# A sequential scan of small matrices, rearranged into moments, one product per step, and outputs taken eight steps at a time

## What was changed

The step is written as W' = (1 - c K'K) W + c K'V. TensorE first makes K'K and K'V of all 64 steps (`moments`), from rows that GpSimd copies and keys that ScalarE masks into two fixed pairs of tiles, a tile of 128 tokens (8 steps) at a time. VectorE and ScalarE make `carry` (1 - c K'K) and `gain` (c K'V) of them. A step of the scan is then one product of `carry_now` with the state on TensorE and one addition of `gain` on VectorE. The 8 states of a tile are kept, ScalarE widens them, and `z` of these 8 steps is made in the next pass (`outputs`), between that pass's steps; ScalarE and VectorE mask it out of PSUM straight into its tile. GpSimd fills `carry_now` and `keys_now`. On TensorE moments and steps are hardware loops. The rows' DMA, the zero fills of the rows, and the round trip of `z` through DRAM are gone. The values and the norm share banks 2 and 3, the keys and their turned form banks 0 and 1. Cut to its core:

```diff
...
-        norm = Norm(core, ctx, "ttt", sem, X, keep_xt=False, order=ORDER)
+        norm = Norm(core, ctx, "ttt", sem, X, keep_xt=False, order=ORDER, banks=(2, 3))
...
-        step_keys = [sb(f"step_keys{i}", [P, BATCH, DK, MB]) for i in range(2)]
...
+        kept = sb("rows", [P, 2 * TILES * D])
+        rows = kept[:, :].rearrange("p (b i h c m) -> p b i h c m", b=BATCH, i=PARTS, h=DK, c=2)
+        z = kept[:, 0:TILES * D].rearrange("p (t d) -> p t d", d=D)
+        rows_now = [sb(f"rows_now{i}", [P, BATCH, DK, 2, P]) for i in range(2)]
+        masked = [sb(f"masked{i}", [P, 2, BATCH, DK, P]) for i in range(2)]
...
+        minus = sb("minus", [P, 2])
+        plus = sb("plus", [P, 2])
+        carry = sb("carry", [P, PARTS, PER_TILE * NBG, PAIR])
+        carry_now = sb("carry_now", [P, PER_TILE * NBG, PAIR])
+        gain = sb("gain", [P, PARTS, PER_TILE * NBG, DH0])
+        state = sb("state", [P, PER_TILE, NBG, DH0])
+        wide_state = sb("wide_state", [P, NBG, PER_TILE, PAIR])
...
-                    sp.wait_ge(z_kept[b], PER_PART * (part + 1) + 1)
-                    for h in range(DK):
-                        sp.dma_start(z_by_step[b, h][:, steps, :], rows[of_step(b, h), steps, P:]).then_inc(z_stored, 16)
-                sp.wait_ge(z_stored, 16 * NBG * (part + 1))
-                sp.dma_start(z[:, BATCH * part:BATCH * (part + 1), :], z_by_tile[part]).then_inc(z_in, 16)
...
                                              norm.xg[:, k, j * P:(j + 1) * P], w[:, k, :],
                                              start=(k == 0), stop=(k == DK - 1))
                     last.then_inc(done, 1)
+            def turn(n):
                 if n + 1 < GROUPS:
-                    norm.tensor(pe, n + 1, norm.banks_read(n))
+                    norm.tensor(pe, n + 1, [(values_out, n + 1)])
                 pe.wait_ge(keys_rotated, n + 1)
-                if n:
-                    pe.wait_ge(keys_done, n)
                 for h in range(DK):
                     for j in range(GT):
-                        last = pe.transpose(B[2 + h][:, j * P:(j + 1) * P], rows_out[n % 2][:, DK * j + h, 0, :],
+                        last = pe.transpose(B[h][:, j * P:(j + 1) * P], of_group(n)[:, DK * j + h, 0, :],
                                             core.ident[:, :])
                 last.then_inc(keys_turned, 1)
-            def step(t, par):
-                pe.wait_ge(step_in, t + 1)
-                for b in range(BATCH):
-                    pe.wait_ge(state_done[b], t + 1)
-                    pe.wait_ge(z_kept[b], t + 1)
+            def moments(i, par):
+                pe.wait_ge(rows_in, i + 1)
+                pe.wait_ge(masked_done, 2 * i + 2)
+                for half in range(2):
+                    pe.wait_ge(carried, 2 * i + half + 1)
                     pe.sem_inc(begun, 1)
-                    for h in range(DK):
-                        for q in range(QUADS):
-                            last = pe.matmul(B[4 + q][of_step(b, h), 0:PAIR], step_keys[par][quad(q), b, h, :],
-                                             state[quad(q), DK * b + h, :], start=True, stop=True)
+                    for b in range(BATCH):
+                        for m in range(2):
+                            for h in range(DK):
+                                at = 2 * P * b + P * m + 2 * PAIR * h
+                                for r in (2 * half, 2 * half + 1):
+                                    for q in range(QUADS):
+                                        last = pe.matmul(B[4 + r][quad(q), at:at + 2 * PAIR],
+                                                         masked[par][quad(r), m, b, h, quad(q)],
+                                                         rows_now[par][quad(r), b, h, :, quad(q)], start=True, stop=True)
+                    last.then_inc(moments_mm, 1)
+            def part(i):
+                for t in range(PER_TILE):
+                    if t % 4 == 0:
+                        pe.wait_ge(carry_in, 2 * i + t // 4 + 1)
+                    for b in range(BATCH):
+                        pe.wait_ge(state_done[b], PER_TILE * i + t + 1)
+                        pe.sem_inc(begun, 1)
+                        for h in range(DK):
+                            for q in range(QUADS):
+                                last = pe.matmul(B[b][quad(q), DH0 * h:DH0 * h + DH0], carry_now[quad(q), at_step(t, b) + h, :],
+                                                 state[quad(q), t, DK * b + h, :], start=True, stop=True)
+                        last.then_inc(step_mm[b], 1)
+                    if 2 <= t <= 5:
+                        outputs(i, (t - 2) // DK, (t - 2) % DK)
+            def outputs(i, b, h):
+                if h == 0:
+                    pe.wait_ge(widened[b], 2 * i + 2)
+                    if b == 0:
+                        pe.wait_ge(keys_in, i + 1)
+                        pe.wait_ge(z_done, i + 1)
+                    pe.sem_inc(begun, 1)
+                at = 2 * PAIR * (DK * b + h)
+                for r in range(QUADS):
+                    for q in range(QUADS):
+                        last = pe.matmul(B[4 + q][quad(r), at:at + 2 * PAIR], keys_now[quad(q), h, b, quad(r)],
+                                         wide_state[quad(q), DK * b + h, 2 * r:2 * r + 2, :], start=True, stop=True)
+                if h == DK - 1:
                     last.then_inc(z_mm[b], 1)
-                for b in range(BATCH):
-                    pe.wait_ge(error_done[b], t + 1)
-                    pe.sem_inc(begun, 1)
-                    for h in range(DK):
-                        for q in range(QUADS):
-                            last = pe.matmul(B[DK * b + h][quad(q), 0:PAIR],
-                                             step_rows[par][of_step(b, h), PAIR * q:PAIR * (q + 1)],
-                                             error[of_step(b, h), q, :], start=False, stop=True, skip_group_check=True)
-                    last.then_inc(change_mm[b], 1)
...
-            with pe.Fori(0, STEPS0 // 2) as i:
-                step(2 * i, 0)
-                step(2 * i + 1, 1)
+            pe.wait_ge(carried, 2 * PARTS + 2)
+            with pe.Fori(0, PARTS) as i:
+                part(i)
             for b in range(BATCH):
-                pe.wait_ge(z_kept[b], STEPS0 + 1)
-                pe.wait_ge(state_done[b], STEPS0 + 1)
+                for h in range(DK):
+                    outputs(PARTS, b, h)
+            pe.wait_ge(z_done, PARTS + 2)
...
+            def mask_keys(i):
+                act.wait_ge(keys_rotated, 2 * (i // GT) + 2)
+                if i >= 2:
+                    act.wait_ge(moments_mm, 2 * (i - 1))
+                for m in range(2):
+                    act.mul(masked[i % 2][:, m, :, :, :], rows[:, :, i, :, 0, :], mask[:, DH0 * m:DH0 * m + 1]
+                            ).then_inc(masked_done, 1)
+            def gains(i):
+                for half in range(2):
+                    act.wait_ge(moments_mm, 2 * i + half + 1)
+                    act.mul(gain[:, i, of_round(half), :], of_moments[:, of_round(half), 1, of_head(0)], plus[:, 0:1]
+                            ).then_inc(gain_half, 1)
+            def widen(i, half):
+                for b in range(BATCH):
+                    act.wait_ge(state_done[b], PER_TILE * i + 4 * half + 4)
+                    if half == 0:
+                        act.wait_ge(z_mm[b], i + 1)
+                    for hd in range(2):
+                        last = act.mul(wide_state[:, of_batch(b), of_half(half), of_head(hd)],
+                                       state[:, of_half(half), of_batch(b), :].rearrange("p t h d -> p h t d"),
+                                       mask[:, DH0 * hd:DH0 * hd + 1])
+                    last.then_inc(widened[b], 1)
+            def outputs(i):
+                for b in range(BATCH):
+                    act.wait_ge(z_mm[b], i + 2)
+                act.mul(z[:, BATCH * i:BATCH * i + BATCH, :].rearrange("p b (h q n) -> p (b h) q n", h=DK, q=QUADS),
+                        of_z[:, 0, :, :, :], mask[:, 0:1]).then_inc(z_half, 1)
...
-            act.copy(rows[:, :, 0:P], core.zero[:, 0:1, 0:P].to_broadcast([P, STEPS0, P])).then_inc(rows_zeroed, 1)
...
+                turned(n)
             act.wait_ge(out_weights_in, 80)
+            act.wait_ge(factors, 3)
+            mask_keys(0)
+            mask_keys(1)
+            for i in range(PARTS):
+                gains(i)
+                if i + 2 < PARTS:
+                    mask_keys(i + 2)
+            for i in range(PARTS):
+                widen(i, 0)
+                if i:
+                    outputs(i - 1)
+                widen(i, 1)
+            outputs(PARTS - 1)
...
+            def carries(i, half):
+                pool.wait_ge(carried, 2 * i + half + 3)
+                if i:
+                    for b in range(BATCH):
+                        pool.wait_ge(step_mm[b], PER_TILE * (i - 1) + 4 * half + 4)
```

(161 more changed lines are left out.)

96 lines of the change are left out of this document (20 added, 76 removed).

## What the kernel has to compute

```python
k = (x @ Wk.T).reshape(B, S, H, Dh).transpose(0, 2, 1, 3)   # then rotated by position
v = (x @ Wv.T).reshape(B, S, H, Dh).transpose(0, 2, 1, 3)
W0 = jnp.broadcast_to(jnp.eye(Dh, dtype=x.dtype), (B, H, Dh, Dh))
inv_n = 2.0 / (MB * Dh)
def step(W, kv):
    kc, vc = kv
    z = jnp.einsum('bhsd,bhde->bhse', kc, W)
    grad = jnp.einsum('bhsd,bhse->bhde', kc, (z - vc) * inv_n)
    return (W - LR * grad, z)
_, zs = lax.scan(step, W0, (k_c, v_c))                      # 64 steps of 16 tokens
...
out = (out - mu) * lax.rsqrt(var + LN_EPS) * ln_gamma + ln_beta
return out @ Wo.T
```

## Baseline

| | |
|---|---|
| median of 3 runs | 2752.18 us |
| lowest, highest | 2747.77, 2755.88 us |
| the profiled execution's own time | 2757.16 us |
| its span in the trace | 2755.4 us |
| TensorE busy | 2365.6 us (86%) |
| VectorE busy | 1892.6 us (69%) |
| ScalarE busy | 1619.6 us (59%) |
| GpSimd busy | 1307.4 us (47%) |
| this stage's first and last work | about 164 and 377 us |
| its steps | 220.9 to 337.0 us |

### Profiler output for the unedited kernel

One profiled execution on the slowest core, in us unless ns is written; L12 is line 12 of the kernel. 1 busy time (PEld: TensorE's weight loads), 2 busy tenths in 40 slices (PEclk: granted clock), 3 DMA queues, 4 the chain that ended last, 5 costly groups with the idle time before them and its releaser, 6 DMA issues. The chain is left out here.

```text
span 2755.4 us, 53212 instructions
## 1 busy us (share of the span) xinstructions
PE 2365.6 (86%) x17192; PEld 2048.6 (74%) x17192; DVE 1892.6 (69%) x3680; ACT 1619.6 (59%) x3145; POOL 1307.4 (47%) x1189
## 2 busy tenths in 40 slices
PE   6977669776999995489999999999999774999994
PEld 5865458644999995478888887888788542999994
DVE  5555546463788886568876885888588462888885
ACT  4325434252788884167765775777577352788884
POOL 0010000067578886155553553555355076678785
PEclk9985579787999998699999999999999887999997
DMA  8523100222788886191000000000000023788786
GB/s 319 186 42 59 38 1 1 62 94 105 200 207 201 203 207 153 35 393 39 0 1 0 0 1 1 0 0 1 1 0 0 19 93 116 200 209 201 199 209 170
DMA packets 195801, 273.24 MB, mean 99 GB/s; under 512 B 52288, under 2 KB 138112, under 8 KB 195584
## 3 DMA queue, kind: packets, MB, share of 16 engines
q1 hardware_dynamic: 131200, 221.18, 25.9%
q0 software_dynamic: 64512, 50.96, 9.5%
HBM read 153.22 MB, written 139.59 MB: 106 GB/s over the span
## 5 line engine op out<-in xcount | busy, mean ns | idle before, releaser
L2135 DVE TENSOR_REDUCE att_bias<-low 128x1 f32<-128x1024 f32 x256 | 312.0, 1219 | 179.7 <-PE low L1921 179.6
L2062 ACT CAST att_turned_hi<-high 128x512 fp32r<-128x512 f32 x512 | 275.3, 589 | 254.8 <-PE high L1931 247.0
L1407 POOL DMA_INDIRECT moe_a_sum<-moe_a_e_y,moe_a_e_row x192 | 306.0, 1594 | 92.7 <-issue 67.4
L1407 POOL DMA_INDIRECT moe_b_sum<-moe_b_e_y,moe_b_e_row x192 | 303.6, 1581 | 93.4 <-issue 70.5
L2176 DVE TENSOR_TENSOR att_turned_lo<-high,att_turned_hi 128x512 fp32r<-128x512 f32 x512 | 326.7, 679 | 1.7 <-ACT att_turned_hi L2062 1.7
L2105 POOL TENSOR_TENSOR att_raw<-att_raw,att_cos 128x512 f32<-128x512 f32 x64 | 81.9, 1280 | 483.9 <-ACT att_raw L2037 483.9
L2041 ACT ACTIVATE att_probs<-low,att_bias 128x1024 f32<-128x1024 f32 x256 | 288.7, 1128 | 16.7 <-DVE att_bias L2135 16.7
L1931 PE MATMUL high<-ident,att_probs 128*128 128x128 f32 x2048 | 266.9, 273 | 0.1
L1931 PEld LDWEIGHTS high<-ident,att_probs 128*128 128x128 f32 x2048 | 237.5, 141 | 38.0 <-issue 0.8
L1942 PE MATMUL high<-att_turned_hi,mla_latent 128*128 128x512 f32 x512 | 217.5, 425 | 1.1 <-DVE att_turned_lo L2176 1.1
L1921 PE MATMUL low<-mla_keys_hi,att_query_hi 128*128 128x512 f32 x512 | 206.7, 404 | 10.0 <-POOL att_query_lo L2109 5.3
(11 more groups left out here) (445 smaller groups left out, 6878.2 us busy)
## 6 DMA issues: line engine op xcount, KB each, us to landing
slots_x<-zero SPq DMA_DIRECT2D x128, 390.0 KB, 5.3
moe_a_e_x<-slots_x SPq DMA_DIRECT2D x64, 390.0 KB, 4.5
moe_b_e_x<-slots_x SPq DMA_DIRECT2D x64, 390.0 KB, 4.7
moe_a_e_w<-in_l_gate_up SPq DMA_DIRECT2D x64, 368.0 KB
moe_b_e_w<-in_l_gate_up SPq DMA_DIRECT2D x64, 368.0 KB, 4.9
moe_a_e_rows<-in_l_down SPq DMA_DIRECT2D x64, 128.0 KB
moe_b_e_rows<-in_l_down SPq DMA_DIRECT2D x64, 128.0 KB
moe_a_e_rows<-in_l_down SPq DMA_DIRECT2D x128, 48.0 KB
```

What stands on the lines that cost most here:

```text
L1407: pool.indirect_dma_start(out=core.sums[name][par], out_offset=bass.IndirectOffsetOnAxis(ap=row[par][:, j:j + 1], axis=0), in_=y[par][:, j ...
L2062: act.copy(turned_hi[par][:, 4 * q:4 * q + 4, j * P:(j + 1) * P], B[4 + q][:, :].rearrange("p (c k) -> p c k", k=P)).then_inc(hi_done[q], 1)
L2135: dve.tensor_reduce(bias[:, j % 2:j % 2 + 1], core.scores[j % 2][:, :], AX, ALU.max, negate=True).then_inc(bias_done, 1)
```

## Measured

Faster: a run takes 0.52% less time than it did.

The changed kernel takes 2739.47 us, the median of 6 runs (2733.95 to 2742.24), against 2753.49 us for the kernel before (6 runs, 2747.77 to 2756.84): a ratio of 0.9948, with a 95% interval of 0.9936 to 0.996, so 14.0 us less. The profiled execution took 2733.95 us, its span 2732.1 us.

What follows compares the result with a forecast made beforehand. The prediction took the scan to be bound by a chain of alternating TensorE and VectorE operations, not an engine's work. Its terms, -49 + 44 + 5 + 0, summed to about 0, with 2 or 3 us given back: 2749 us, between 2726 and 2775.

Steps and rivals of the forecast that it cites:

- The chain halves, the scan takes about 68 us, 49 less: Scan stage: one burst and one VectorE addition remain per step, so the scan takes about 68 us instead of 117.
- The predicted step of 0.75 us: Scan: one step as 0.15 + 0.41 + 0.19, about 0.75 us, so 48 us for 64 steps.
- TensorE's output matmuls: Scan: output matmuls of the tile before stretch four steps of eight, some 1.5 us a tile.
- VectorE's output operations: Scan: VectorE's four output operations add 1.1 us a tile.
- The moments cost 41 us at 20 ns an instruction, and 3 more around them: Before the scan: 2048 new matmul instructions at 20 ns, 41 us, plus 3 us for masking and the last carries.
- The projection gets about 5 us longer, net: Projection: turns wait for values and keys copied from the same banks, ScalarE's 7.03 us fill goes; about 5 us longer net.
- The last outputs take 6 us where the wait for the DMA of z took 5.5: End of the scan: the last outputs, 6 us, replace the 5.50 us wait for the DMA of z.
- TensorE left at the full clock gives back 2 or 3 us in the output projection: Before the output projection: a TensorE left at the full clock gives back 2 or 3 us.
- The strongest way to the other side: Moments at clock 0.50, 27 ns each, 55 us; outputs stretch the scan by 6; 2772 us. Chance of slower: 0.32.
- The sum, about 0, with 2749 us: Whole kernel: -49 + 44 + 5 + 0, about 0, predicted as 2749 us.

## Afterwards

### Why the time fell, and where the prediction was right or wrong

The main cause of the 14.0 us is the shorter chain of the scan. Each of its 64 steps had two bursts of TensorE and two operations of VectorE one behind the other and now has one of each: from the first product to the last state it takes 64.9 us instead of 117.7, 52.8 us less, as the two traces show. With each step's burst and addition run twice in a row the scan took 120 us and the kernel 2795.6 us, above the 2756.15 us of the kernel before beside it, so it is the length of the chain that counts. The new work that stands ahead of the scan, products of keys with keys and values for all steps, takes back 38.7 us. The remaining 2 us of the stage come from its start, its end and the output projection.

Point by point, the steps of the prediction:

- *The chain halves, the scan takes about 68 us, 49 less.* Right: 64.9 us, 52.8 less. The total is nearer than its terms, which missed in both directions. The predicted step of 0.75 us measured 0.80. TensorE's output matmuls were put at 1.5 us a pass, 12 in all; without them the kernel took 2732.92 us, 6.6 less, and a later pass was only 0.3 us shorter. VectorE's output operations were put at 1.1 us a pass, and the first pass that has them takes 7.59 us against 7.11, 0.5 more. And a term was missing: the first pass took 12.1 us against 7.1 to 7.6 for the others.
- *The moments cost 41 us at 20 ns an instruction, and 3 more around them.* The kind was right; the size was 38.7 us in all, and that it came so near is partly luck, for two errors met. An instruction came every 14.7 ns in steady work, 3.76 us per tile of 128 tokens. But the first two tiles took 16.3 us instead of 8.1, since TensorE waited for instructions that ran for the first time. With both loops written out every pass pays that: 2809.66 us, 70.2 more, with 33 more packets of 16.4 KB in the instruction queue. Written out, the moments took 60.0 us and the scan 113, so the change is faster only as loops. The Trainium skill, "Runtime: NRT & Kernel Launch", "Instruction fetch mechanics", says that instructions come in blocks of 16 KiB over a DMA queue of the engine; the trace agrees, 0.54 MB in 33 packets. That section of the Trainium skill also calls the cost of the fetch mostly hidden and says that kernels prefer full unrolling where possible; here the measurement decides the other way.
- *The projection gets about 5 us longer, net.* Wrong, and this is the step that failed: the stretch up to the moments got 0.9 us shorter. The projection itself did get longer, as said, 48.3 us from the first product to the first moment against 44.7 to the first step. What the prediction left out is that the removed fill on GpSimd had held VectorE: beside the 6.92 us fill four `tensor_scalar` of the norm took 5.59 us, without it 1.38, and the first projection starts 4.4 us earlier. The prediction counted only the other fill, 7.03 us on ScalarE. With a fill of the same size put back on GpSimd the kernel took 2745.57 us, 6.1 us more. Why the projection itself takes 3.6 us longer, and what the removed ScalarE fill gave back, was not tested. The Trainium skill, "SBUF — State Buffer", "SBUF: two separate sides", states that VectorE in some modes and GpSimd take one port pair in turn, for a whole instruction; the trace agrees, as the first of the four `tensor_scalar` ended at 170.94 us, 0.14 us after the fill.
- *The last outputs take 6 us where the wait for the DMA of z took 5.5.* Right: from the last state to the statistics 5.2 against 5.5 us.
- *TensorE left at the full clock gives back 2 or 3 us in the output projection.* Wrong: TensorE stayed at 0.50 (1.2 GHz) through moments and scan and to 332 us, and the first output product took 5.45 us instead of 6.36, 0.9 less, where the next one, at 1.00, took 3.72.
- *The strongest way to the other side: the moments stay at clock 0.50, at 27 ns an instruction, 55 us, 2772 us.* Half of it came true. The clock was 0.50, but an instruction came every 14.7 ns. The 27 ns assumed four 32x32 tiles side by side. The order of the matmuls keeps eight in turn; with only four in turn, one row quadrant at a time, it was 22.3 ns, the moments took 50.4 us and the kernel 2748.9 us, and with four in turn but two row quadrants and two PSUM banks 22.4 ns and 2750.44 us. Even those orders stay below the kernel before, by 0.15 to 0.18%.
- *The sum, about 0, with 2749 us.* The time was inside the range, but the sum promised about 3 us and the kernel gained 14.0. In the traces the stage got 15.9 us shorter. Against the sum 6 us come from the stretch up to the moments (0.9 less where 5 more was said), 4 from the scan and 5 from the moments with what stands around them; the clock in the output projection takes 2 back.

What sets the 14.7 ns when eight tiles are in turn was not isolated: 89 ns per tile shared by eight would allow 11.1, so something else, possibly the issue of instructions, comes in between. Nor was it tried whether all sixteen tiles in turn would be faster.

### What to carry to other kernels

Where two engines pass a state back and forth, count the links of the chain and move everything that doesn't need the state out of it, even if the total of work grows: TensorE's idle time in the chain takes other products nearly for free (22.5 us of matmuls cost 6.6 here, 4.0 of it in the first pass). Write such bodies of hundreds of small matmuls as hardware loops (70.2 us here), and change the tile of the array with every matmul, over eight different tiles rather than four (9.4 us here; sixteen were not tried). That GpSimd is idle does not make a zero fill on it free: look at what VectorE does beside it.

### What the runs showed of the hardware that was not expected

- Code that runs for the first time holds up TensorE's small matmuls. The written-out loops needed 33 more instruction packets and 70.2 us, 2.1 us for each 16.4 KB; in a hardware loop only the first pass paid, 12.1 us against 7.1 in the scan.
- TensorE stays at clock 0.50 although matmuls of 32x32 tiles follow without a gap: in the order with four tiles of one row quadrant in turn it was busy 28.00 us of 28.00 at 0.50, as the busy time of that kernel by stretch shows. A dense row of small matmuls didn't raise the clock.

```profile
236.00:264.00 28.00, 28.00 (x1302) 27.61 (x1292) 12.70 (x31) 9.62 (x18) 5.81 (x10) 0.50 0.00 0
```

- A memory fill on GpSimd, of a tile that VectorE doesn't touch, slows `tensor_scalar` on VectorE from 1.38 to 5.59 us for four (the first ended 0.14 us after the fill) and leaves the statistics (`bn_stats`) at 1.40 us.
